# Expert tiles of two 64-row blocks, with each block's weights copied into a ring

**Trace summary.** The page is one execution under the profiler, slowest core; times in us unless marked ns, Lnnn a source line. Parts: engine busy times, 40 slices in busy tenths (PEclk is TensorE's granted clock), DMA queues, the critical chain, the costliest instruction groups (busy, mean ns, idle before and its releaser), DMA issues. The chain is left out here.

```text
span 1369.3 us, 24200 instructions
## 1 busy us (share of the span) xinstructions
PE 1089.5 (80%) x8646; PEld 755.8 (55%) x8647; DVE 586.2 (43%) x1737; ACT 393.5 (29%) x939; POOL 85.7 (6%) x128
## 2 busy tenths in 40 slices
PE   1999999898987989786882399945878978369993
PEld 0677667565564757464562277732745655237772
DVE  5271335415261656476585022216742662512222
ACT  2123213322323535242340133312521531012230
POOL 2000000000000000000001300022000000040004
PEclk9999999999999989897895599987979989569997
DMA  9100000000000000480004111118300000021113
GB/s 241 55 3 3 0 2 3 1 1 2 1 2 1 1 1 1 95 252 1 0 1 104 55 46 46 49 44 200 108 1 0 1 1 1 24 70 49 49 43 106
DMA packets 32136, 57.09 MB, mean 42 GB/s; under 512 B 3557, under 2 KB 28870, under 8 KB 31018
## 3 DMA queue, kind: packets, MB, share of 16 engines
q1 hardware_dynamic: 28856, 48.47, 13.1%
q0 software_dynamic: 3072, 6.30, 1.6%
q10 hardware_dynamic: 114, 1.04, 0.3%
HBM read 41.83 MB, written 13.86 MB: 41 GB/s over the span
## 5 line engine op out<-in xcount | busy, mean ns | idle before, releaser
L1932 PE MATMUL banks<-gu,sxT 96*128 x496 | 178.8, 505 | 0.8 <-issue 0.4
L215 PE MATMUL banks<-xT,weights 96*96 96x512 f32 (+3 forms) x288 | 143.2, 646 | 1.1 <-ACT xT L616 0.9
L1333 ACT ACTIVATE work<-banks,nmax 128x128 f32<-128x128 f32 (+1 forms) x288 | 105.3, 417 | 107.2 <-DVE nmax L1372 107.1
L1993 DVE TENSOR_TENSOR h<-sg,banks 128x384 f32<-128x384 f32 x62 | 34.3, 554 | 237.3 <-ACT sg L1975 227.1
L1932 PEld LDWEIGHTS banks<-gu,sxT 96*128 96x128 f32 x496 | 93.1, 198 | 55.0 <-issue 8.2
L1372 DVE TENSOR_REDUCE nmax<-banks 128x2 f32<-128x256 f32 (+1 forms) x144 | 80.1, 556 | 63.6 <-PE banks L1277 61.0
L1252 PE MATMUL banks<-K,Q 96*128 96x128 f32 (+1 forms) x384 | 84.7, 347 | 11.2 <-PEq L88 11.2
L215 PEld LDWEIGHTS banks<-xT,weights 96*96 96x96 f32 (+3 forms) x288 | 51.9, 187 | 71.9 <-issue 64.4
L555 PE MATMUL banks<-Q,K 64*98 64x196 f32 (+2 forms) x960 | 73.3, 291 | 9.6 <-ACT work L688 9.5
L688 ACT ACTIVATE work<-banks 98x1024 f32<-98x1024 f32 (+1 forms) x48 | 49.1, 1023 | 109.0 <-PE banks L555 109.0
L1381 DVE COPY work<-banks 128x256 f32<-128x256 f32 (+1 forms) x144 | 79.0, 549 | 0.4
(11 more groups left out here) (253 smaller groups left out, 1640.7 us busy)
## 6 DMA issues: line engine op xcount, KB each, us to landing
gu<-in_L2f_gu SPq DMA_DIRECT2D x1, 6912.0 KB, 36.8
xin<-slots_in SPq DMA_DIRECT2D x62, 96.0 KB, 1.9
slots_out<-y SPq DMA_DIRECT2D x62, 96.0 KB
gu<-in_L3f_gu SPq DMA_DIRECT2D x1, 5184.0 KB, 29.3
dn<-in_L2f_dn SPq DMA_DIRECT2D x1, 4608.0 KB, 47.4
slots_in<-zeros SPq DMA_DIRECT2D x1, 2976.0 KB, 23.1
dn<-in_L3f_dn SPq DMA_DIRECT2D x1, 2592.0 KB, 35.1
gu<-in_L2f_gu SPq DMA_DIRECT2D x1, 2304.0 KB, 13.1
```

Source lines behind the costliest of these rows:

```text
L215: ins = nc.tensor.matmul(out, lhs(k, rows), rhs(k, rows), start=(k == 0), stop=(k == 1))
L1333: ins = nc.scalar.activation(w.Pr[0:rows, s % 3, hh, 0:lay.width(t)], S(s)[0:rows, hh, 0:lay.width(t)], ACT.Exp, bias=w.nmax[0:rows, s % 4 ...
L1932: ins = nc.tensor.matmul(banks[:, 2 + 2 * par + n, 0:EF], w.sxT[:, par, k, :], w.gu[:, bass.ds(e, 1), k, n * EF:(n + 1) * EF].rearrange("p ...
```

**Timings so far.**

- median of 3 runs: 1379.57 us (1378.12 to 1382.87)
- profiled execution: 1371.08 us, span 1369.3 us
- TensorE matmul busy: 1089.5 us (80%)
- VectorE, ScalarE, GpSimd busy: 586.2, 393.5, 85.7 us
- gate-and-up matmuls (L1932): x496, 178.8 us busy
- down matmuls (L1949): x372, 71.5 us busy
- turning a tile (L1922), turning hidden values (L1941): 25.1 us, 30.6 us busy
- product of gate and up (L1993), emptying the turned values (L1999), both VectorE: 34.3 us, 34.1 us busy
- TensorE waits for the first tiles (L1922): 53.0 us
- granted clock, profiled execution: 0.89

**Reference program.**

```python
logits = x2d @ w_router
...
gu = x2d @ w_gate_up[e]              # 192 -> 2 x 384
gate, up = jnp.split(gu, 2, axis=-1)
h = jax.nn.silu(gate) * up
out = out + combine[:, e:e + 1] * (h @ w_down[e])   # 384 -> 192
```

**Patch.** Every expert's share is rounded up to blocks of 64 rows, and a tile is two blocks, each with an expert of its own. The worst case becomes 24 tiles with 16 experts and 20 with 8 (28 with the shared ones). The two blocks of a tile take the two column halves of TensorE's array (output rows 0 to 63 and 64 to 127). The 192 input channels are split as 128 + 64 instead of 96 + 96; the last 64 stand twice, on row halves, so that the gate part uses rows 0 to 63 and the up part rows 64 to 127. To this end rows of `slots_in` have 256 elements instead of 192. The weights of a block are copied from the stored experts into a ring of two tiles: gate and up (2 copies of 128 x 1152 per tile) by VectorE, down (2 of 128 x 576) by ScalarE in the stage of 8 and by GpSimd in the stage of 16. TensorE's addresses are now fixed, and the copying engines read the expert numbers. The norm weight of L2f's router input is now applied where the rows are kept, on GpSimd. Six experts' weights instead of four are loaded late.

```diff
-SORTED_TILES = {E: PICKS + E - 1 for E in (16, 8)}
-SLOT_TILES = SORTED_TILES[16]
-assert SLOT_TILES == SORTED_TILES[8] + TILES
+BLOCK = 64
+Q_EXPERTS = 6
+SORTED_TILES = {E: (PICKS * P // BLOCK + E) // 2 for E in (16, 8)}
+SLOT_TILES = {16: SORTED_TILES[16], 8: SORTED_TILES[8] + TILES}
+MOST_TILES = max(SLOT_TILES.values())
+GW, DW = 3 * EF, EF // P * C
+XW = 2 * P
...
+            for lo, hi, at in ((0, C, 0), (P, C, C)):
+                dst = w.M[:, span(ip * PT, PT), at:at + hi - lo]
+                if first:
+                    nc.gpsimd.tensor_tensor(dst, xn[:, :, lo:hi], w.nw2_row[:, None, lo:hi].to_broadcast([P, PT, hi - lo]),
+                                            ALU.mult).then_inc(kept, 1)
+                else:
+                    nc.gpsimd.tensor_copy(dst, xn[:, :, lo:hi]).then_inc(kept, 1)
+            pool.wait_ge(kept, 2)
...
-            chain(nc.vector.tensor_scalar(w.count[:, :], total[:, PICKS - 1, :], float(P - 1), None, ALU.add))
-            chain(nc.vector.tensor_scalar(w.count[:, :], w.count[:, :], P.bit_length() - 1, None, ALU.logical_shift_right))
+            chain(nc.vector.tensor_scalar(w.count[:, :], total[:, PICKS - 1, :], float(BLOCK - 1), None, ALU.add))
+            chain(nc.vector.tensor_scalar(w.count[:, :], w.count[:, :], BLOCK.bit_length() - 1, None, ALU.logical_shift_right))
...
+        def expert_of(eng, i, b):
+            at = slice(2 * i + b, 2 * i + b + 1) if isinstance(i, int) else bass.ds(i * 2 + b, 1)
+            return eng.value_load(w.tile_expert[0:1, at], min_val=0, max_val=w.stored - 1)
...
-            def expert_of(i):
-                at = slice(i, i + 1) if isinstance(i, int) else bass.ds(i, 1)
-                return pe.value_load(w.tile_expert[0:1, at], min_val=0, max_val=w.stored - 1)
-
             def turn(i, par, half):
                 pe.wait_ge(x_loaded[par], half * 16 + 16)
                 pe.wait_ge(xT_out, i + 1)
                 for c in range(2):
-                    ins = nc.tensor.transpose(banks[0:CH, par, c * P:(c + 1) * P], w.xin[:, par, c * CH:(c + 1) * CH],
-                                              ident[:, :])
+                    ins = nc.tensor.transpose(banks[:, par, c * P:(c + 1) * P], w.xin[:, par, c * P:(c + 1) * P], ident[:, :])
                 ins.then_inc(x_turned, 1)
 
             def up(i, par, half):
-                e = expert_of(i)
+                pe.wait_ge(gu_copied, i + 1)
                 pe.wait_ge(xT_out, i + 3)
                 pe.wait_ge(h_done, i + 1)
-                for k in range(2):
+                for n in range(2):
+                    for b in range(2):
+                        r = slice(b * BLOCK, (b + 1) * BLOCK)
+                        nc.tensor.matmul(banks[r, 2 + 2 * par + n, 0:EF], w.sxT[:, par, 0, r],
+                                         w.gw[:, par, b, n * EF:(n + 1) * EF], start=True, stop=False)
+                for b in range(2):
                     for n in range(2):
-                        ins = nc.tensor.matmul(banks[:, 2 + 2 * par + n, 0:EF], w.sxT[:, par, k, :],
-                                               w.gu[:, bass.ds(e, 1), k, n * EF:(n + 1) * EF].rearrange("p o f -> p (o f)"),
-                                               start=(k == 0), stop=(k == 1))
+                        r, k = slice(b * BLOCK, (b + 1) * BLOCK), slice(n * (C - P), (n + 1) * (C - P))
+                        ins = nc.tensor.matmul(banks[r, 2 + 2 * par + n, 0:EF], w.sxT[k, par, 1, r],
+                                               w.gw[k, par, b, 2 * EF:GW], start=False, stop=True)
                 ins.then_inc(gu_done, 1)
...
             def down(i, par, half):
-                e = expert_of(i)
+                pe.wait_ge(dn_copied, i + 1)
                 pe.wait_ge(hT_out, i + 2)
                 pe.wait_ge(y_out, i + 1)
                 for f in range(NF):
-                    ins = nc.tensor.matmul(banks[:, 7, 0:C], w.ehT[:, par, f, :],
-                                           w.dn[:, bass.ds(e, 1), f, :].rearrange("p o c -> p (o c)"),
-                                           start=(f == 0), stop=(f == NF - 1))
+                    for b in range(2):
+                        r = slice(b * BLOCK, (b + 1) * BLOCK)
+                        ins = nc.tensor.matmul(banks[r, 7, 0:C], w.ehT[:, par, f, r], w.dw[:, par, b, f * C:(f + 1) * C],
+                                               start=(f == 0), stop=(f == NF - 1))
                 ins.then_inc(down_done, 1)
 
             pe.sem_inc(x_turned, 2)
             pe.sem_inc(gu_done, 2)
             pe.sem_inc(h_turned, 2)
             pe.sem_inc(down_done, 2)
-            pe.wait_ge(w.experts_loaded, 16 * (len(w.expert_loads) + len(w.last_loads)))
-            pipeline(pe, SLOT_TILES, ((turn, 0), (up, 1), (turn_hidden, 2), (down, 3)))
+            pipeline(pe, tiles, ((turn, 0), (up, 1), (turn_hidden, 2), (down, 3)))
...
                 act.wait_ge(x_turned, i + 3)
                 act.wait_ge(gu_done, i + 1)
-                for c in range(2):
-                    ins = nc.scalar.activation(w.sxT[:, par, c, :], banks[0:CH, par, c * P:(c + 1) * P],
-                                               ACT.Identity if w.nw2 is not None else ACT.Copy,
-                                               scale=1.0 if w.nw2 is None else w.nw2[:, c:c + 1])
-                ins.then_inc(xT_out, 1)
+                nc.scalar.activation(w.sxT[:, par, :, :].rearrange("p c t -> p (c t)"), banks[:, par, 0:2 * P],
+                                     ACT.Copy).then_inc(xT_out, 1)
+
+            def copy_down(i, par, half):
+                owners = [expert_of(act, i, b) for b in range(2)]
+                act.wait_ge(down_done, i + 1)
+                for b, e in enumerate(owners):
+                    ins = nc.scalar.activation(w.dw[:, par, b, :], w.dn[:, bass.ds(e, 1), :].rearrange("p o f -> p (o f)"),
+                                               ACT.Copy)
+                ins.then_inc(dn_copied, 1)
...
-            pipeline(act, SLOT_TILES, ((x_evacuate, 0), (gate, 1), (y_evacuate, 3)))
+            act.wait_ge(w.experts_loaded, 16 * (len(w.expert_loads) + len(w.last_loads)))
+            pipeline(act, tiles, ((x_evacuate, 0), (copy_down, 2), (gate, 1), (y_evacuate, 3)) if w.shared else
+                     ((x_evacuate, 0), (gate, 1), (y_evacuate, 3)))
...
+            def copy_up(i, par, half):
+                owners = [expert_of(dve, i, b) for b in range(2)]
+                dve.wait_ge(gu_done, i + 1)
+                for b, e in enumerate(owners):
+                    ins = nc.vector.tensor_copy(w.gw[:, par, b, :], w.gu[:, bass.ds(e, 1), :].rearrange("p o f -> p (o f)"))
+                ins.then_inc(gu_copied, 1)
...
-            pipeline(dve, SLOT_TILES, ((hidden, 1), (h_evacuate, 2)))
+            dve.wait_ge(w.experts_loaded, 16 * (len(w.expert_loads) + len(w.last_loads)))
+            pipeline(dve, tiles, ((copy_up, 0), (hidden, 1), (h_evacuate, 2)))
...
-            if w.shared:
+            def copy_down(i, par, half):
+                owners = [expert_of(pool, i, b) for b in range(2)]
+                pool.wait_ge(down_done, i + 1)
+                for b, e in enumerate(owners):
+                    ins = nc.gpsimd.tensor_copy(w.dw[:, par, b, :], w.dn[:, bass.ds(e, 1), :].rearrange("p o f -> p (o f)"))
+                ins.then_inc(dn_copied, 1)
+
+            if not w.shared:
+                pool.wait_ge(w.experts_loaded, 16 * (len(w.expert_loads) + len(w.last_loads)))
+                pipeline(pool, tiles, ((copy_down, 0),))
+            else:
                 scatter(nc, env, w, scattered)
...
-    x.gu, x.dn = sb("gu", [CH, x.stored, 2, 2 * EF]), sb("dn", [P, x.stored, EF // P, C])
+    x.nw2_row = None if x.shared else env.small["L2f_norm2_row"]
+    x.gu, x.dn = sb("gu", [P, x.stored, GW]), sb("dn", [P, x.stored, DW])
...
+    early = x.stored if x.shared else n - Q_EXPERTS
...
-    x.xin, x.sxT = sb("xin", [P, 2, C]), sb("sxT", [CH, 2, 2, P])
+    x.xin, x.sxT = sb("xin", [P, 2, XW]), sb("sxT", [P, 2, 2, P])
+    x.gw, x.dw = sb("gw", [P, 2, 2, GW]), sb("dw", [P, 2, 2, DW])
...
+def _gate_up(np, w):
+
+    first = w[:, 0:P].transpose(1, 0, 2)
+    rest = w[:, P:].transpose(1, 0, 2)
+    return np.concatenate([first, np.concatenate([rest[..., 0:EF], rest[..., EF:]], 0)], 2)
```

More of the change, by code:

```diff
@@ L280, in _ @@
             sp.dma_start(env.slots_in.rearrange("(t p) c -> p t c", p=P),
-                         env.zeros[:, None, :].to_broadcast([P, SLOT_TILES, C])).then_inc(env.slots_zeroed, 16)
+                         env.zeros[:, None, :].to_broadcast([P, MOST_TILES, XW])).then_inc(env.slots_zeroed, 16)
         @block.gpsimd
@@ L1572, in _ @@
                 for lo, hi in shared_tiles(8):
-                    chain(nc.gpsimd.memset(w.tile_expert[:, lo:hi], 8))
+                    chain(nc.gpsimd.memset(w.tile_expert[:, 2 * lo:2 * hi], 8))
         if before is not None:
@@ L1697, in _ @@
             pool.wait_ge(normed, 1)
```

(75 more changed lines are left out.)

**Estimate beforehand.** TensorE was taken to bound both expert stages; gains of 39 us (stage of 16) and 20 us (stage of 8), less about 3 us, gave 1379.6 - 56 = 1323 us, 8 times in 10 between 1300 and 1347.

**After the run.** Faster: a run takes 2.3% less time than it did.

The changed kernel takes 1348.81 us (median of 10 runs, 1341.94 to 1368.18) against 1380.08 us before (median of 10, 1373.38 to 1399.14). The ratio is 0.9773, 95% interval 0.9746 to 0.9801: 31 us faster, where 56 were forecast; 1348.81 us lies just above the upper bound of 1347. The profiled execution took 1343.84 us with a span of 1342.0 us. Medians in this text are over all executions of a kernel, while ratios and their intervals leave out those that ran slower than usual at a lower granted clock and compare with the kernel before run beside them.

What follows compares the result with a forecast made beforehand.

Steps and rivals of the forecast that it cites:

- The direction and the place: Both expert stages, where TensorE sets the pace: faster by over 0.3% at chance 0.91, 1323 us against 1379.6.
- the copies of the weights stay below the period: Expert tiles: VectorE needs 0.55 + 0.55 us plus two copies of about 0.8 us, 2.7 us against about 3.7.
- The unpriced reads of the expert number: Expert stages: reads of the expert number move to the copying engines; no cost was given.
- the two reasons for which the range reached up to 1347 us: Expert stages: unpriced expert-number reads on the copying engines, and slower copies, could push the time up.
- The period becomes about 3.7 us: Expert stages: time per tile falls from 4.11 to about 3.7 us.
- The halves of the array do work side by side: Gate-and-up product: eight half-width matmuls of 384 columns cost less than four full ones, about 2.25 us instead of 2.75.
- the price of a pair: Gate-and-up product: matmuls running in pairs count 0.55 of a single one each.
- the product's 2.25 us: Gate-and-up product per tile: 8 x 0.344 x 0.55 + 8 x 0.344 x 0.27, about 2.25 us instead of 2.75.
- The price of fours: Gate-and-up product: matmuls running in fours count 0.27 each, citing L1270's four column groups at 44 ns per 128 columns.
- the last four tiles hide behind the gathers: Stage of 8: gathers start once sorted tiles are stored, so the four tiles after add nothing; stage gains 20 us.
- 3 us were set aside for losses: Whole kernel: about 3 us go back to wider rows, wider sort tables and the first copies.
- The strongest way to slower: Expert stages: column halves run one after the other, period 6.6 us, kernel near 1452 us; slower overall had chance 0.07.

**Why the prediction was partly right and partly wrong.**

**The main cause of the gain is the number of tiles.** The stage of 16 experts runs 24 tiles instead of 31, and 20 sorted tiles instead of 23 stand before the gathers in the stage of 8. With the block scheme kept and only the old counts put back, the kernel took 1392.55 us, 0.8% more than the kernel before (interval 0.4 to 1.2%), while with the new counts it takes 1348.81 us. Blocks of 64 rows gain by rounding each expert's share up less, and on the whole by nothing else.

**The direction and the place were right.** TensorE set the pace before and does after: busy 50.00 of 50 us at a granted clock of 1.00 in both expert stages. The prediction had the copies of the weights stay below the period, with two of about 0.8 us per tile on VectorE. They took 825 ns on average, and with all its work VectorE is busy 32.28 of 50 us there. The unpriced reads of the expert number did not reach the path: the gaps before the copies are 11.6 us in 50, and runs with every copy and read kept had periods of 3.92 and 3.81 us. So neither of the two reasons for which the range reached up to 1347 us came about; that the measured time lies so close to it is luck.

**The step that failed is the period of a tile: "The period becomes about 3.7 us".** It is 4.22 us. The halves of the array do work side by side, as was argued. The prediction lowered the gate-and-up product by 0.5 us, raised the down product by 0.1 and left the two turns at their old price. Taken from the start of one group of matmuls to the start of the next, at full clock (us):

| from | before | matmuls alone | changed kernel |
|---|---|---|---|
| gate-and-up product, first part (128 rows) | 2.58 (both parts) | 1.29 | 1.44 |
| gate-and-up product, second part (64 rows) | | 0.64 | 0.80 |
| hidden turns | 0.33 | 0.33 | 0.48 |
| down product | 0.98 | 0.98 | 1.13 |
| turn | 0.22 | 0.22 | 0.37 |
| period | 4.11 | 3.46 | 4.22 |

"Matmuls alone" is an estimate: the intervals of the kernel before, with what runs in pairs counted half and what runs in fours a quarter. The changed kernel pays 0.15 to 0.16 us more in every one of the five intervals, 0.76 us in all, and each of the five ends where the shape of the array in use changes: first part (128 x 64), second part (64 x 64), hidden turns (128 x 128), down product (128 x 64), turn (128 x 128). The prediction priced the matmuls and not the borders between them; it took the price of a pair from stretches where one shape runs for long. In its own terms, the product fell by 0.34 us instead of 0.5, the down product rose by 0.15 instead of 0.1, and 0.30 us came on top in the turns, whose matmuls had not changed.

That the product's 2.25 us look right beside the 2.24 measured is luck: its measure there was the length of a group (2.75 us before), not the 2.58 us until the next one starts. The price of fours, 0.27 of a single matmul, does not follow from the row given for it either: 44 ns for 128 columns, beside half of the 257 ns for 256, are 0.34. It was still nearer to what was measured, 0.25 if 0.15 us of the 0.80 go to the border.

| kernel | changes of shape per tile | period, us | above the matmuls' sum | per change |
|---|---|---|---|---|
| before | 0 between full and half | 4.11 | 0 (it is the yardstick) | |
| one 128-column down matmul | 3 | 3.92 | 0.46 | 0.15 |
| same matmuls, grouped by shape | 3 | 3.92 | 0.46 | 0.15 |
| both products 128 columns wide | 2 | 3.81 | 0.35 | 0.18 |
| changed kernel | 5 | 4.22 | 0.76 | 0.15 |

The run that was only grouped by shape settles it: with nothing but the order changed, the same matmuls and copies take 0.30 us less, and the kernel took 1337.19 us (ratio to before 0.9646, 0.9558 to 0.9733). In the trace one sees it on the weight loads: after a change of shape, the first load begins with the first matmul (816.84 us for both), where in the kernel before it began 0.32 us earlier, and in the grouped run, where equal shapes meet, 0.11 and 0.16 us earlier. The Trainium skill, in "TensorEngine Tiling (Array Packing)", section "Tiling Modes", says that changing the tiling mode, not just the tile, drains TensorE. The traces agree, and put 0.15 to 0.18 us per change on it here. That is an average: in the grouped run single borders cost 0.09 to 0.16 us, and 0.05 us remain in each of the two intervals that end without a change; what these are is not shown. By the period alone, (4.22 - 3.7) x 44 tiles = 23 us of the forecast gain are missing.

**A second step failed: that the last four tiles hide behind the gathers.** From the first gather to the end it took 32.7 us before and 39.8 us after. The emptying of the down product waits 5.2 and 10.3 us for y buffers whose stores have not landed, and the last load of the shared tiles is issued 27.5 us after the first gather instead of 19.6. With the gathers held back until all tiles were stored, these waits vanished, so it is the gathers that slow the stores; that run took 1352.81 us, no less than the changed kernel, since the gathers then come later. Why they slow the stores more in this kernel than before (5.4 and 5.3 us of waiting then) is not settled. With the old counts the end is as long (40.3 us), so the number of tiles is not the reason; with both products 128 columns wide it is 32.3 us.

**The rest is small and partly luck.** 3 us were set aside for losses. The stretch before the first scatter came out 1.9 us longer and L3a with the sorting for the stage of 8 2.7 us longer, but executions of one and the same code differ there by 4 us each, so these say nothing of the allowance. The stage of 16 gained 29.5 us, 3.4 more than 31 x 4.11 - 24 x 4.22 = 26.1: among other things its first four gate-and-up products start within 11.5 us instead of 13.6, the first of them at a granted clock of 0.50, the lower of TensorE's two levels, where the shorter product saves more. The prediction did not look at this start. Together, 23 us from the period and 7 from the end, less these 3, are most of the 29 us by which the two profiled executions (27.3 us apart) fell short of 56.

**The strongest way to slower did not occur.** Had the column halves run one after the other, the period would have been 6.6 us; the twelve half-width instructions of the down product take 1.13 us where the six full ones took 0.98.

**What to carry to other kernels.**

When a kernel uses parts of the array, count per loop pass how often consecutive matmuls change the shape in use, and price each border (0.15 us here, on average) beside the matmuls; grouping equal shapes got back 0.30 of 0.76 us per tile without touching a matmul. When work is padded to blocks, the count of padded tiles on the path times the period was the reliable part of the forecast here (29.3 us measured for 7 tiles of 4.22 us, 29.5). Work that is to hide behind indirect gathers may not hide if it needs its own stores to land while they run: here it added 7 us.

**What was not expected of the hardware.**

- A change of the array's shape costs about 0.15 us though TensorE waits for no other engine, and the next weight load is not begun ahead across it.
- VectorE's copy of 128 x 1152 takes 750 to 760 ns in the stage where ScalarE does the other copies, but 743 to 1271 ns (median 781) where GpSimd copies beside it; GpSimd's copies of 128 x 576 take 662 to 1220 ns there. In the timeline the pair of VectorE's copies that began while GpSimd was copying took 1.93 us and the pair that began 0.24 us before GpSimd's end 1.51 us. TensorE waited for these copies 0.8 us in all, at the start of the stage.
- With the gathers under way, the store of 96 KB that followed the emptying at 1303.66 us let the next use of its buffer begin only at 1324.97 us, about 21 us later. With the gathers held back, none of the last four emptyings waited for a store.
